# A group's third layer in one piece in place of six

### Which function is being tuned?

```python
def _cin_layer(X0, Xi, W, b):          # X0 [B, 39, 16], Xi [B, Fi, 16], W [128, 39 * Fi]
    Wr = W.reshape(H, F0, Fi)
    return jnp.einsum('hjk,bjd,bkd->bhd', Wr, X0, Xi) + b[None, :, None]

Xi = X0
res = []
for W, b in [(W0, b0), (W1, b1), (W2, b2)]:
    Xi = _cin_layer(X0, Xi, W, b)
    res.append(Xi.sum(axis=2))
return jnp.concatenate(res, axis=1)    # [1024, 384]
```

### What does the change do?

The third layer of a group is spread over `R_CHUNKS` chunks from chunk `R_FROM - CHUNKS` of the group's second tile on. Before, these were six, from chunk 8 of the second tile to chunk 3 of the third, with 6 or 7 fields (12 or 14 records) ahead of each. Now all 39 fields go ahead of chunk 8. What waits for what, and where the other engines have their work, stays as it was.

```diff
-R_FROM, R_CHUNKS = CHUNKS + 8, 6
+R_FROM, R_CHUNKS = CHUNKS + 8, 1
```

### What did one profiled run look like?

How to read it: one execution, slowest core, us unless ns; L and a number is a source line. 1 busy time by engine, 2 the same in 40 slices (tenths; PEclk the granted TensorE clock), 3 DMA queues, 4 the chain that set the end, 5 groups by cost and what they waited for, 6 DMA issues and landing times.

```text
span 1165.6 us, 21579 instructions
## 1 busy us (share of the span) xinstructions
PE 1152.4 (99%) x5478; PEld 960.2 (82%) x5478; DVE 998.9 (86%) x2987; ACT 942.5 (81%) x3135; POOL 992.7 (85%) x1067
## 2 busy tenths in 40 slices
PE   7999999999999999999999999999999999999998
PEld 4788888888888888888888888888888888888887
DVE  6899996999879897899978999799997999969985
ACT  6888886888778887788868888588985888958873
POOL 6899996999969998799978999689996999969994
DMA  9322220222211222112222212222112222112000
GB/s 338 131 88 90 91 90 5 89 88 90 91 27 70 88 89 91 65 42 79 89 88 91 65 32 88 87 91 91 55 43 85 90 91 91 26 66 90 10 22 39
DMA packets 53756, 92.44 MB, mean 79 GB/s; under 512 B 42624, under 2 KB 47104, under 8 KB 49408
## 3 DMA queue, kind: packets, MB, share of 16 engines
q1 hardware_dynamic: 53056, 90.54, 22.3%
q10 hardware_dynamic: 576, 0.53, 0.1%
HBM read 84.21 MB, written 1.57 MB: 74 GB/s over the span
## 4 chain that ended last, share of the span: by engine, by line
PE 94%; POOL 2%; SPq 1%; DMA 1%; DVE 1%; ACT 1%; issue 0%; POOLq 0%; DVEq 0%; ACTq 0%
PE y L312 24%; PE y L310 24%; PE y L311 24%; PE third L361 6%; PE x_ps L310 4%; PE x_ps L312 4%; PE x_ps L311 4%; PE third L310 2%; PE third L311 2%; PE third L312 2%; POOL acc_a L696 1%; SPq L260 1%; DMA xa<-x_all 1%; POOL w_l L721 1%; PE x_ps L323 1%
## 5 line engine op out<-in xcount | busy, mean ns | idle before, releaser
L696 POOL TENSOR_TENSOR acc_a<-acc_a,prod 128x512 f32<-128x512 f32 x508 | 665.4, 1310 | 101.9 <-ACT prod L449 67.3
L449 ACT ACTIVATE prod<-y,xn 128x128 f32<-128x128 f32 x2032 | 584.5, 379 | 155.2 <-PE y L312 143.7
L584 DVE SCALAR_TENSOR_TENSOR acc_d<-y,xn,acc_d 128x128 f32<-128x128 f32 x2192 | 621.4, 342 | 71.2 <-PE y L312 66.2
L310 PE MATMUL y<-w_h,x_h 128*128 128x512 f32 (+1 forms) x1280 | 501.2, 392 | 2.1 <-DVE x_l L558 1.8
L312 PE MATMUL y<-w_h,x_l 128*128 128x512 f32 (+1 forms) x1280 | 497.7, 389 | 0.0
L311 PE MATMUL y<-w_l,x_h 128*128 128x512 f32 (+1 forms) x1280 | 496.5, 388 | 0.0
L312 PEld LDWEIGHTS y<-w_h,x_l 128*128 128x128 f32 x1280 | 240.5, 188 | 50.4
L310 PEld LDWEIGHTS y<-w_h,x_h 128*128 128x128 f32 x1280 | 241.1, 188 | 47.7 <-DVE x_l L558 2.1
L311 PEld LDWEIGHTS y<-w_l,x_h 128*128 128x128 f32 x1280 | 241.4, 189 | 46.1
L449 ACT ACTIVATE acc_a<-y,xn 128x128 f32<-128x128 f32 x512 | 146.9, 375 | 37.9 <-PE y L312 33.2
L419 ACT ACTIVATE z_h<-z 128x512 fp32r<-128x512 f32 (+1 forms) x220 | 135.1, 614 | 3.7 <-DVE z L539 2.4
(11 more groups left out here) (56 smaller groups left out, 754.3 us busy)
## 6 DMA issues: line engine op xcount, KB each, us to landing
xa<-x_all SPq DMA_DIRECT2D x30, 2304.0 KB, 8.7
diag_h<-xn_h SPq DMA_DIRECT2D x256, 10.0 KB, 1.8
diag_l<-xn_l SPq DMA_DIRECT2D x256, 10.0 KB, 1.8
xn<-x_row SPq DMA_DIRECT2D x32, 80.0 KB, 8.3
w_s<-w SPq DMA_DIRECT2D x1, 2496.0 KB, 15.1
pair<-w SPq DMA_DIRECT2D x9, 256.0 KB, 10.2
xa<-x_all SPq DMA_DIRECT2D x2, 1024.0 KB, 11.7
xa<-x_all SPq DMA_DIRECT2D x2, 768.0 KB, 9.7
```

Of the source, the lines that this page charges most:

```text
L310: pe.matmul(out_, w_h, m_h, start=start, stop=False)
L449: last = act.activation(dst[:, s, :], y[bank][:, s, :], ACT.Copy, scale=xn[g % 2][:, t, CJ * c + s:CJ * c + s + 1])
L584: step = dve.scalar_tensor_tensor(out=acc, in0=y[bank][:, s, :], scalar=x, in1=acc if f else b1_row[:, :], op0=ALU.mult, op1=ALU.add)
L696: return pool.tensor_tensor(out_, in0, in1, ALU.add)
```

### How long did it take before?

| | |
|---|---|
| median of three runs | 1167.82 us |
| the profiled execution, its span | 1167.39 us, 1165.6 us |
| TensorE busy | 1152.4 us (99%) |
| VectorE, ScalarE, GpSimd busy | 998.9, 942.5, 992.7 us (86%, 81%, 85%) |
| granted TensorE clock | 1.00 |
| chain that ended last | TensorE 94% of the span, 6% of it the third layer |
| a record of the third layer | mean 275 ns, overlapping the next |
| the last group's third layer, in one piece | 78 records in 8.97 us |

### What happened to the run time?

About level: a run takes 0.19% more time than it did.

The kernel with one piece takes 1170.55 us in the median of 19 runs (1168.97 to 1171.51), against 1168.1 us for the kernel before, timed beside it (1167.53 to 1169.39). The ratio of the new time to the old is 1.0019, with a 95% interval of 1.0012 to 1.0026: slower by about 2.4 us.

A forecast was written before the change was run, and what follows sets the result against it. TensorE was taken to bound the kernel, its arithmetic unchanged; the only cost counted was a stall of about 0.3 us in seven groups, 2.1 us. The forecast was 1169.6 us, range 1167.0 to 1172.4.

The forecast's parts named there:

- a boundary between the pieces costs nothing: On TensorE, switching between third- and second-layer work was claimed free, at 0.111 us a record, so one piece saves nothing.
- The loss of up to 0.1 us a group: In the single piece of 78 records, 8.7 to 8.8 us long, at most 0.1 us a group lost to the pitch.
- The two chains to the copy: After the piece, TensorE has 4.7 us of work before the next sums; VectorE needs 5.0 or 5.1 through its copy.
- The stall: TensorE waits about 0.3 us at the next sums for VectorE to copy the third layer's result out of the shared bank.
- The sum: TensorE's stall of about 0.3 us in each of seven groups, 2.1 us in all.
- The stronger slowdown: VectorE's copy comes one step of 0.7 us later in seven groups: 4.9 us, 1172.7 us; slower overall had chance 0.40.
- running dry costs no time by itself: During the piece no bank is filled and other engines run dry; free, as TensorE needs none until four banks are full.

### Why was the prediction right, and what it left out?

**The main cause of the 2.4 us is TensorE's wait for the copy of the third layer's result.** The sums and that result lie in one PSUM bank, so the next sums wait until VectorE has copied it out. With six pieces VectorE stood ready and waited for the result. With one piece the result is early, but VectorE has been idle for 7.4 us and must first work through what stands ahead of the copy in its order. The sums come 0.33 us late in each of seven groups, and the stretch from the third layer's first record to those sums grows from 13.42 to 13.71 us: 7 x 0.29 = 2.0 us, within the interval of the measured 2.4 (1.4 to 3.0). The trace shows a second change, a product of VectorE that takes 1.66 us in place of 0.69 (told below). With that taken away and the wait left, the kernel was still slower than before (ratio 1.0016, interval 1.0007 to 1.0025); with both taken away it was not (0.9991, 0.9982 to 1.0000). The Trainium skill, "PSUM — Partial Sum Buffer", section "PSUM bank collisions raise a hardware error", says that the hardware neither arbitrates nor stalls when two engines touch one bank, so that it has to be guarded by semaphores, bank by bank in the simple version. No run here shows an access without that guard; what the guard costs here is the 0.33 us of the trace.

**That a boundary between the pieces costs nothing** held within 0.04 us a group: with the wait gone the stretch is 13.38 us in one piece and 13.42 in six. The loss of up to 0.1 us a group that the forecast allowed for did not come.

**The two chains to the copy** were forecast as 4.7 us for TensorE and 5.0 for VectorE, from the end of the piece. Measured, TensorE would have been free after 4.75 us and the sums started after 5.08. The stall was forecast as 0.3 us and was 0.33. A little of that is luck: VectorE's copy was done after 4.93 us, not 5.0, and the forecast had no term for the 0.15 us from the end of the copy to the first sums, which makes up for it. The sum was forecast as 2.1 us, against 2.0 in the stretches of the trace and 2.4 in the medians. The spans of the two profiled executions differ by 1.6 us only. After the change the sums' weight loads waited for GpSimd's low parts 10 times (4.4 us) in place of 18 (6.3 us), which may give a part back; the profiled execution is also the fastest of the 19. The time was forecast as 1169.6 us, with a range of 1167.0 to 1172.4, and measured as 1170.55; the forecast's own sum, 1167.82 + 2.1, gives 1169.9. The direction and the size were right. The stronger slowdown that it named, a copy one step of 0.7 us later and 1172.7 us, did not come. The largest chance, 0.53, was on a change within 0.2%: the ratio of 1.0019 lies just inside, and its interval reaches past it.

**That running dry costs no time by itself** held only with a condition that the forecast did not see. The standstill moves GpSimd's first addition for the next tile onto VectorE's product of two SBUF operands, which then takes 1.66 us in place of 0.69. In the changed kernel this doesn't show in the time, since TensorE's wait for the copy gives the others 0.33 us; that the forecast came out without this cost is luck. With the copy taken out before VectorE's first chunk behind the piece, the wait was gone and the kernel still took 1170.55 us (ratio 1.0018): ScalarE waited 0.42 us for the product, GpSimd's low parts came 0.2 to 0.5 us later over the next five tiles, and the sums' weight loads waited 30 times for GpSimd's low parts (11.7 us) in place of 18 (6.3 us). With seven products reading one factor from PSUM as well, the product took 0.69 us and the ratio was 0.9991 (0.9982 to 1.0000). With those products alone mended and the copy left where it was, the ratio was 1.0016 (1.0007 to 1.0025). So the wait for the copy is sufficient for the loss, and a second cause of the same size lies ready behind it. The two don't add: the wait for the copy is time in which the lag of the other is made up. Counted from the first sums behind the second group's piece, GpSimd's next low part was done after 6.49 us before the change, after 6.54 with it, and after 6.91 with the copy taken out early.

The Trainium skill, "SBUF — State Buffer", section "Who interferes with whom", says that a VectorE instruction with two SBUF inputs contends with a GpSimd instruction that reads SBUF, that the ports they share are an exclusive lock, and that issue order decides who blocks. The traces agree: with the early copy GpSimd's addition, issued first, runs from 330.91 to 332.21, and the product, begun at 331.09, ends at 332.77, 0.56 us behind it. With one input in PSUM the product took 0.69 us beside the same addition.

### What carries over to other kernels?

Before moving a long stretch of work on the busiest engine, list who copies its result out and what stands ahead of that copy in that engine's order: after a standstill the whole list has to be worked off from the start. When a wait is removed and the time does not move, look for the next wait in line before giving up the cause: here both had to go for the 0.2% to come back. A standstill also shifts engines against each other, so look for operations that now meet; a duration that jumps from 0.69 to 1.66 us in seven of 31 cases told of it here.

### What was not expected of the hardware?

- TensorE's granted clock fell in the two kernels that made the copy later still. With one piece and the copy one of VectorE's chunks later TensorE stood still for 3.1 us in each of seven groups. In the second of them the clock was 0.50 (1.2 GHz) from 336.72 to 340.10 us, and 1.00 again behind it. The mean clock was 0.987 and the kernel took 1202.97 us. Of the 34.8 us over the kernel before, the waits are only 21.8 by the profile (22.9 from start to start). With six pieces and the same late copy the waits were 2.2 us each, 15.2 in all, the clock fell behind four of the seven, its mean was 0.994 and the loss 23.1 us. In the changed kernel's profiled execution none of the seven waits of 0.33 us was followed by such a fall.
- Going back and forth between third-layer matmuls (two records each in the trace) and second-layer ones (one record) cost next to nothing: the same work took 13.42 us in six pieces and 13.38 in one.
